# A graph convolution and a mixture of experts in one kernel: counting a batch in its own turn, and another order at the end

## The edit

The counting matmuls (`rank`) and the places (`places`) of a batch move from slot 0 of the next turn to slot 7 of its own, and the gate moves one slot ahead. The counts are held in bank 3 instead of bank 4, which the jobs' results also use; the wait for earlier results goes, and `convolve` waits until the counts were read. The turns with a single job are others; the number of jobs is the same. Behind the loop, the last batch's normalise, gate, count and send come ahead of most of the last two jobs; the results of these come behind the signal that all rows are routed, and the first step's features ahead of the lists. The weights of the first two fixed steps are loaded earlier. The late list is tested so that, when block 1 is empty, the blocks behind it are not tested.

```diff
-    JOBS_AT = {t: 1 if t < JT2 or t % 3 == 0 else 2 for t in range(JT, TURNS + 1)}
+    ONE_JOB = (31, 34, 37, 39, 43, 46, TURNS - 1)
+    JOBS_AT = {t: 1 if t < JT2 or t in ONE_JOB else 2 for t in range(JT, TURNS + 1)}
...
+        def rank_bank(b):
+            return bank[3] if b < NB - 1 else bank[4] if b < NB else bank[0]
... SP, behind the loop
-            job_rows_in(TURNS, 1)
             sp.wait_ge(S["agg_ps"], GROUPS)
...
+            sp.wait_ge(S["dist_ok"], NW)
+            load_weights(0, 0)
+            load_w1(1, 1)
+            job_rows_in(TURNS, 1)
             store_x1(NB)
...
             job_weights_in(TURNS, 1)
-            sp.wait_ge(S["w_in0"], 16 * NJ)
-            load_weights(0, 0)
-            sp.wait_ge(S["sent_t"], 16 * 2)
-            sp.wait_ge(S["out_x1"], 16 * (XB + 2))
-            sp.wait_ge(S["w_in1"], 32 * NJ)
-            load_weights(1, 1)
... each engine, the late list
-            with sp.Fori(0, LATE // 8) as blk:
-                with sp.If(need(sp, late(blk, 0, 0)) > 0):
...
+            with sp.If(need(sp, late(0, 0, 0)) > 0):
+                late_block(0)
+                with sp.If(need(sp, late(1, 0, 0)) > 0):
+                    with sp.Fori(1, LATE // 8) as blk:
+                        with sp.If(need(sp, late(blk, 0, 0)) > 0):
+                            late_block(blk)
... DVE, in a turn
-                        if t - 1 in BATCH_AT:
-                            places(BATCH_AT[t - 1], BW)
...
+                    if i == 5 and b is not None:
+                        gate_first(b, BW)
                     if i == 6 and b is not None:
-                        gate_first(b, BW)
-                    if i == 7 and b is not None:
                         gate_second(b, BW)
+                    if i == 7 and b is not None and t < TURNS - 1:
+                        places(b, BW)
             fix_column(NB)
-            if JOBS_AT[TURNS - 1] == 2:
-                job_results(TURNS - 1, 1)
+            residuals(NB, TW)
             job_features(TURNS, 0)
+            variances(NB, TW)
             places(NB - 1, BW)
-            residuals(NB, TW)
-            variances(NB, TW)
             norms(NB, TW)
-            job_results(TURNS, 0)
             gate_first(NB, TW)
-            job_features(TURNS, 1)
             gate_second(NB, TW)
             places(NB, TW)
-            job_results(TURNS, 1)
...
             first_steps(then)
+            job_features(TURNS, 1)
...
-            dve.sem_inc(S["routed"], 1)
+            with dve.Else():
+                ch[0] = at_branch
+                dve.sem_inc(S["routed"], 1)
+                job_results(TURNS, 0)
+                job_results(TURNS, 1)
...
+            feats(fixed(0))
             list_open()
             list_slice(0)
-            feats(fixed(0))
... PE
 def convolve(b, n):
...
+                    pe.wait_ge(S["cnt_ok"], min(b, NB - 1))
 def rank(b, n, jobs_done):
-                held = bank[4] if n == BW else bank[0]
+                held = rank_bank(b)
... PE, in a turn
                     if slot == 0:
-                        if t - 1 in BATCH_AT:
-                            rank(BATCH_AT[t - 1], BW, FIRST_JOB.get(t, 0))
...
+                    if slot == 7 and b is not None and t < TURNS - 1:
+                        rank(b, BW, 0)
                     if slot == 7 and JOBS_AT.get(t) == 2:
-                        down_job(t, 1, placed)
+                        down_job(t, 1, 0)
+            convolve(NB, TW)
             rank(NB - 1, BW, FIRST_JOB[TURNS])
-            convolve(NB, TW)
             turn_job(TURNS, 0)
+            turn_rows(NB, TW)
+            logits(NB, TW)
             up_job(TURNS, 0)
+            rank(NB, TW, 0)
+            turn_job(TURNS, 1)
             down_job(TURNS, 0, NB)
-            turn_rows(NB, TW)
-            turn_job(TURNS, 1)
-            logits(NB, TW)
             up_job(TURNS, 1)
-            rank(NB, TW, 0)
             down_job(TURNS, 1, NB)
```

More of the change, by code:

```diff
@@ L518, in _, with load_w1, load_w2, load_weights @@
                 sp.dma_start(xd[0:n, j, :], x[w * P:w * P + n, :]).then_inc(S[f"xd_in{j}"], 16)
-            def load_weights(e, j, small=False):
-                sp.dma_start(w1_sb[:, j, :, :], w1[bass.ds(e, 1), :, :].rearrange("o (k p) f -> p (o k) f", p=P)).then_inc(S[f"w_in{j}"], 16)
-                sp.dma_start(w2_sb[:, j, :, :], w2[bass.ds(e, 1), :, :].rearrange("o (t p) d -> p (o t) d", p=P)).then_inc(S[f"w_in{j}"], 16)
+            def load_w1(e, j):
+                sp.dma_start(w1_sb[:, j, :, :], w1[bass.ds(e, 1), :, :].rearrange("o (k p) f -> p (o k) f", p=P)).then_inc(S[f"xd_in{j}"], 16)
+            def load_w2(e, j):
+                sp.dma_start(w2_sb[:, j, :, :], w2[bass.ds(e, 1), :, :].rearrange("o (t p) d -> p (o t) d", p=P)).then_inc(S[f"xd_in{j}"], 16)
+            def load_weights(e, j):
+                load_w1(e, j)
+                load_w2(e, j)
             sp.wait_ge(S["near_idx_ok"], 1)
@@ L648, in _ @@
                 sp.wait_ge(S[f"sent{i}"], 16 * BW * (XB // 2))
+            sp.wait_ge(S["sent_t"], 16 * 2)
+            sp.wait_ge(S["out_x1"], 16 * (XB + 2))
             sp.wait_ge(S["routed"], 1)
-            for u in range(XSLOTS):
+            load_rows(fixed(0))
+            load_w2(1, 1)
+            for u in range(1, XSLOTS - 1):
                 load_rows(fixed(u))
             sp.dma_start(b2_rows, b2.rearrange("(o e) d -> o e d", o=1).to_broadcast([P, NE, D])).then_inc(S["b2_in"], 16)
+            sp.wait_ge(S["l1_ps"], FB2 * NJ)
+            load_rows(fixed(XSLOTS - 1))
             for u in range(NE):
@@ L656, in _, with late_block @@
                 step_loads(fixed(u), fixed(u + 2) if u + 2 >= NE else None, fixed(u + 4) if u + 4 >= NE else None)
-            with sp.Fori(0, LATE // 8) as blk:
-                with sp.If(need(sp, late(blk, 0, 0)) > 0):
[L659 to L662, removed]
+            def late_block(blk):
+                with sp.Fori(0, 2) as q:
+                    for i in range(4):
+                        with sp.If(need(sp, late(blk, q, i)) > 0):
+                            step_loads(late(blk, q, i), late(blk, q, i + 2), late(blk, q, i + 4))
+            with sp.If(need(sp, late(0, 0, 0)) > 0):
[4 more added lines that the diff above has]
+                            late_block(blk)
             for i in range(4):
@@ L771, in _ @@
             send(NB, (NB - 1) % 2)
-            if JOBS_AT[TURNS - 1] == 2:
-                scatter_job(TURNS - 1, 1)
-            scatter_job(TURNS, 0)
             pool.wait_ge(S["rows_ok"], NB + 1)
@@ L780, in _ @@
                     bounds_check=last_row, oob_is_err=False).then_inc(S["sent1" if s < BW else "sent_t"], 16)
-            scatter_job(TURNS, 1)
             pool.wait_ge(S["order_known"], 1)
@@ L786, in _ @@
             with pool.If(n_bad > 0):
+                scatter_job(TURNS, 0)
+                scatter_job(TURNS, 1)
                 def turn_of(step, frm, w, n):
@@ L847, in _ @@
                 put_turn(NW - 1, LAST, out[(NW - 1) * P:N, :])
+            with pool.Else():
+                scatter_job(TURNS, 0)
+                scatter_job(TURNS, 1)
             pool.wait_ge(S["routed"], 1)
-            pool.wait_ge(S["out_x1"], 16 * (XB + 2))
             def put_results(st):
@@ L864, in _, with late_block @@
             pool.wait_ge(S["tail_ok"], 2)
[L865 to L875, removed]
+            def late_block(blk):
+                with pool.Fori(0, 2) as q:
+                    for i in range(4):
+                        st = late(blk, q, i)
+                        with pool.If(need(pool, st) > 0):
+                            put_results(st)
+                            for t in range(2):
+                                m = i % 2 * 2 + t
+                                pool.wait_ge(S[f"out_done{m}"], 16 * JB[m // 2] + 16 + st.half * 16)
+                                pool.sem_inc(S["tick"], 1)
+            with pool.If(need(pool, late(0, 0, 0)) > 0):
+                late_block(0)
+                with pool.If(need(pool, late(1, 0, 0)) > 0):
+                    with pool.Fori(1, LATE // 8) as blk:
+                        with pool.If(need(pool, late(blk, 0, 0)) > 0):
+                            late_block(blk)
         @block.scalar
@@ L1018, in _ @@
                     job_bias(t, 0)
+                if JT <= t < TURNS:
                     job_relu(t, 0)
@@ L1026, in _ @@
                     feat_step(b, n)
-                if JOBS_AT.get(t) == 2:
+                if JOBS_AT.get(t) == 2 and t < TURNS:
                     job_bias(t, 1)
@@ L1030, in _ @@
                     exp_step(b, n)
+                if t == TURNS:
+                    job_relu(t, 0)
+                    job_bias(t, 1)
                 if JOBS_AT.get(t) == 2:
@@ L1056, in _, with late_block @@
             act.wait_ge(S["hid_ok"], FT * (NJ + NE))
[L1057 to L1067, removed]
+            def late_block(blk):
```

(58 more changed lines are left out.)

## What the kernel has to compute

```python
x = x + gnn(layernorm(x), r, W, y, edges)      # rows summed over 200,000 edges
h = layernorm(x)
probs = softmax(h @ gate_w + gate_b)
idx = argmax(probs); prb = probs[idx]
one_hot = jax.nn.one_hot(idx, E)
pos = (cumsum(one_hot, axis=0) * one_hot).sum(-1) - 1   # place of a node in its expert
kept = pos < C
buf = zeros(E, C, D).at[idx, pos].set(h, mode="drop")
y = relu(buf @ w1 + b1) @ w2 + b2
x = x + y[idx, pos] * (prb * kept)
```

## Baseline

| what | value |
|---|---|
| median of 3 runs | 2710.86 us (2706.59 to 2713.72) |
| profiled execution, its own time | 2714.21 us |
| its span | 2712.7 us |
| TensorE matmul busy | 2104.7 us (78%) |
| GpSimd busy | 1815.7 us (67%) |
| VectorE busy | 1189.1 us (44%) |
| TensorE busy from 1100 to 1600 us | 402.17 of 500, granted clock 0.79 |
| TensorE busy from 1600 to 2000 us | 366.47 of 400, granted clock 0.90 |
| TensorE busy from 2000 to 2450 us | 404.29 of 450, granted clock 0.94 |
| TensorE busy from 2450 to 2550 us | 71.09 of 100, granted clock 0.79 |

### Profiler output for the unedited kernel

The page is one execution under the profiler, slowest core; times in us unless marked ns, Lnnn a source line. Parts: engine busy times, 40 slices in busy tenths (PEclk is TensorE's granted clock), DMA queues, the critical chain, the costliest instruction groups (busy, mean ns, idle before and its releaser), DMA issues.

```text
span 2712.7 us, 37758 instructions
## 1 busy us (share of the span) xinstructions
PE 2104.7 (78%) x11022; PEld 1933.9 (71%) x11023; DVE 1189.1 (44%) x4175; ACT 468.7 (17%) x1200; POOL 1815.7 (67%) x1881
## 2 busy tenths in 40 slices
PE   2058777777777777777887998989988988998796
PEld 1038766766677676667777888888887878887685
DVE  8772222211121123433444455555654656654653
ACT  1361111100000001111111221212221221222121
POOL 6757777777777777777777767766677666761111
PEclk7575555555555566767888898988888999997898
DMA  9468566555564434445656556656666565665552
GB/s 260 119 186 237 163 174 170 155 165 166 158 171 140 128 113 125 142 136 173 185 183 205 187 188 214 211 188 205 216 192 209 187 215 189 204 192 159 183 203 70
DMA packets 286829, 479.18 MB, mean 177 GB/s; under 512 B 38881, under 2 KB 185601, under 8 KB 286542
## 3 DMA queue, kind: packets, MB, share of 16 engines
q0 software_dynamic: 90880, 245.83, 30.8%
q1 hardware_dynamic: 177902, 198.79, 23.3%
q10 hardware_dynamic: 17888, 32.67, 3.6%
HBM read 384.22 MB, written 97.54 MB: 178 GB/s over the span
## 4 chain that ended last, share of the span: by engine, by line
PE 54%; DVE 16%; POOL 15%; issue 11%; DMA 2%; DVEq 1%; ACT 0%; POOLq 0%; SPq 0%; ACTq 0%
PE bank L1983 22%; POOL arena L719 13%; PE bank L2065 10%; PE bank L2079 8%; PE bank L2010 4%; PE bank L2186 3%; PE bank L2197 3%; DVE arena L1352 2%; POOL arena L700 1%; DMA arena<-z_table,arena 1%; PE bank L1933 1%; DVE nodes L1363 1%; PE bank L2028 1%; DVEq L1357 1%; DVE arena L1143 1%
## 5 line engine op out<-in xcount | busy, mean ns | idle before, releaser
L719 POOL DMA_INDIRECT arena<-z_table,arena x1568 | 1513.6, 965 | 497.2 <-issue 491.4
L1983 PE MATMUL bank<-arena 128*128 128x96 f32 (+1 forms) x6272 | 1124.6, 358 | 324.4 <-issue 144.4
L1983 PEld LDWEIGHTS bank<-arena 128*128 128x128 f32 x6272 | 1090.6, 270 | 358.2 <-issue 211.0
L1363 DVE TENSOR_TENSOR nodes<-nodes,bank 128x192 f32 (+1 forms) x392 | 128.1, 327 | 1241.0 <-PE bank L1983 1184.7
L2065 PE MATMUL bank<-arena,nodes 128*128 128x256 f32 x1184 | 290.4, 407 | 37.8 <-DVE arena L1546 37.7
L2065 PEld LDWEIGHTS bank<-arena,nodes 128*128 128x128 f32 x1184 | 239.7, 206 | 78.2 <-DVE arena L1546 40.7
L2079 PE MATMUL bank<-nodes,early_block 128*128 128x256 f32 x1184 | 262.7, 380 | 0.0
L2079 PEld LDWEIGHTS bank<-nodes,early_block 128*128 128x128 f32 x1184 | 222.2, 190 | 28.7
L1007 ACT ACTIVATE early_block<-bank,early_block 128x256 f32<-128x256 f32 x296 | 124.2, 470 | 574.6 <-PE bank L2065 574.3
L1352 DVE TENSOR_TENSOR arena<-iota_b,arena 128x384 f32<-128x384 bf16 (+1 forms) x392 | 194.7, 497 | 0.3 <-issue 0.3
L734 POOL DMA_INDIRECT xs<-arena,send_idx x92 | 92.5, 1006 | 125.3 <-DVEq L1519 101.2
(11 more groups left out here) (334 smaller groups left out, 1777.6 us busy)
## 6 DMA issues: line engine op xcount, KB each, us to landing
nodes<-in_L_ffn_w SPq DMA_DIRECT2D x74, 1024.0 KB, 5.9
xs<-zeros ACTq DMA_DIRECT2D x124, 257.0 KB
arena<-z_table,arena POOLq DMA_INDIRECT x1568
arena<-in_L_ffn_w SPq DMA_DIRECT2D x22, 1024.0 KB, 6.7
nodes<-xs SPq DMA_DIRECT2D x37, 514.0 KB, 4.1
arena<-in_x SPq DMA_DIRECT2D x98, 128.0 KB
arena<-in_x SPq DMA_DIRECT2D x24, 512.0 KB, 5.2
out<-arena SPq DMA_DIRECT2D x24, 512.0 KB
```

Of the source, the lines that this page charges most:

```text
L719: nc.gpsimd.indirect_dma_start(gath[:, slot, t, :], None, z_table, bass.IndirectOffsetOnAxis(ap=idx_ring[:, half, s * GT + t:s * GT + t + ...
L1363: nc.vector.tensor_tensor(where, where, held[:, 0:KD * width].rearrange("p (k c) -> p k c", k=KD), ALU.add).then_inc(S["agg_added"], 1)
L1983: last = nc.tensor.matmul(held[:, k * width:(k + 1) * width], gath[:, slot, t, k * P:(k + 1) * P], panel(j, width)[:, t, :], start=(t == 0 ...
```

## Timing with the edit

Run time went up by 1.5%.

The changed kernel takes 2750.2 us (median of 6 runs, 2743.7 to 2754.18) against 2710.88 us before (6 runs). The ratio is 1.015, with a 95% interval of 1.0127 to 1.0173: slower by 39 us. The profiled execution has a span of 2748.8 us against 2712.7 us, 36.1 us more.

The account below looks back on a forecast made before the run. It took TensorE's own work to set the pace from about turn 30 to the end of the edge groups; 26 + 10 + 8 - 4 + 8 = 48 us off 2710.9 gave 2663 us, range 2640 to 2692.

Parts of the forecast that it names:

- 36 of its 48 us to the loop: Edge-group loop from turn 30: 26 us from the count's waits plus 10 us from spreading blocks.
- TensorE's own work sets the pace there: From about turn 30 to the end of the edge groups, only TensorE's standstills were held to count.
- shortened the loop by 26 us: Counting matmul, 1100 to 2460 us: 26 credited of 32.5 us waiting for earlier blocks' results and the choice of expert.
- Blocks spread over turns without a batch: Turns with neither batch nor second block: gather losses shrink; 10 us credited of 94.9 us lost to gathers.
- The choice should mostly be ready, or nearly: Count behind its own turn's last group: little waiting for the expert choice, which had cost 11.6 us in 5 waits.
- The forecast's own way to the slower side: Count waits 2.3 us for the choice in each of 23 batches, end gains nothing: about 2732 us; slower, chance 0.06.
- The 20.9 us of the count's waits for results: Counting matmul, 1100 to 2460 us: 11 waits for an earlier block's results in its bank, not needed in its own.
- 33.1, which the forecast had held to stay: TensorE's waits for block features in the edge groups: 33.1 us, expected to remain.
- 8 us less by the lists behind the features: Between last down product and first expert step: list work moves behind the first features, saving about 8 us.
- 4 us more for the last batch's chain: Last batch's chain ahead of the two blocks: TensorE idle while norms are made, about 4 us more.
- 8 us less for tests of empty blocks: Behind the last scatter, 20.0 us to the end: five or six fewer tests give some 8 us.

## Looking back

### Why the prediction was wrong

The main cause of the slowdown of 39 us is the new spread of the expert blocks over the turns, a part of the change that the forecast counted as a gain of 10 us. With the new spread and nothing else the kernel took 2742.36 us against 2706.08 us of before on the same chip; with the old spread put back the changed kernel fell from 2750.2 to 2717.96 us.

The forecast gave 36 of its 48 us to the loop, from the premise that TensorE's own work sets the pace there, so that a wait taken from it is time saved. That premise failed. With the old spread put back, the count in its own turn alone should have shortened the loop by 26 us; from turn 30 to the last addition it took 1022.9 us instead of 1011.3. In the changed kernel TensorE's waits in the loop sum to 133 us, before to 102 us: most of them are waits for what stands behind VectorE's work on the blocks, and that work stayed.

- **Blocks spread over turns without a batch: forecast 10 us less, measured some 17 us more.** The forecast argued that turns with neither batch nor second block lose time to gathers, and that filling them evens the load. The waits read as gathers did go (36.3 to 5.4 us from turn 30 on). But a turn with two blocks takes 57 to 60 us on the mean whether it carries a batch or not, and without a batch most of TensorE's stops there are waits for a block's passage through VectorE. The old spread had three turns with one block and no batch (43 to 50 us, mean 45.6); the new one has single blocks beside a batch (46 us at the prices of before) and two blocks with little else for TensorE to do while VectorE makes results. The same kinds of turns in the kernel before, with no block lost, took 2729.74 us against 2712.5.

- **A block lost: not in the forecast, 13 to 19 us.** Whether a block finds 256 rows of one expert depends on its turn. In turn 45 the fullest expert had 255 rows waiting for both blocks, so one block more than before ran on nothing, and a twelfth step of 14.3 us followed at the end. With the single block moved from turn 46 to 45 there were 11 steps and 2733.77 us instead of 2750.2. The forecast took blocks as work that only changes its place. The numbers to see this by are in the inputs, not in the trace.

- **"The choice should mostly be ready, or nearly" failed in the turns with one block.** The count behind the last group of its own turn waited 37.6 us for the choice in six turns, 4.9 to 7.0 us each, from turn 30 on, against 7.5 us in three turns before (over the whole run 51.0 us in 8 waits against 15.0 us in 6). VectorE makes a block's results, 7 us, ahead of the gate, and without a second block TensorE is through its last two groups in 4 us. With those results moved into the next turn the count waited 10.9 us and the kernel took 2733.35 us, 12 to 17 us less. The forecast's own way to the slower side named this wait and the direction was right, but it put 2.3 us on each of 23 batches: in turns with two blocks, where an up product stands between, the count did not wait at all, and in those with one it waited nearly three times as long.

- **The 20.9 us of the count's waits for results: the wait went, the time was not saved.** In its own bank the count waited for no results any more. But VectorE makes the next block's features (the copy that its up product reads) behind the same results, and TensorE came to that wait earlier: the up products waited 85.1 us for features instead of 33.1, which the forecast had held to stay, and 84.5 us with the old spread. Of the 52 us more, some 37 stand ahead of a turn's first block (4.9 us in 4 turns before, 42.4 us in 12 after), a few products behind the count's old place; that is more than the 20.9 us that went. Ahead of second blocks the order on VectorE is shown as the reason by one exchange: with the second block's features ahead of the first block's results the waits for features fell from 84.5 to 42.2 us, and the kernel with the old spread went from 1.0035 to 0.995 of before. For the first blocks it is read from the trace and no run tests it. The Trainium skill ("PSUM — Partial Sum Buffer", section "Engine vs sequencer instructions") calls VectorE's queue strict first in, first out; the trace agrees: the features' copy of 0.68 us ran at 1623.3 us, behind results that began at 1614.8, with the transposes done at about 1614.3.

- **The end was about right.** Forecast were 8 us less by the lists behind the features, 4 us more for the last batch's chain, and 8 us less for tests of empty blocks: 12 us together. The first two can be read apart: from the last down product to the first expert step it is 8.0 us instead of 17.8 (9.8 less), and from the last addition to the end of that product 59.8 us instead of 52.5 (7.3 more). The last scatter's end lies 14.4 us ahead of the end of the span (2734.38 to 2748.8) instead of 20.0, 5.6 us less. That makes 8 us together.

The two halves of the change, measured apart, sum to more than the whole: the new spread alone 36 us more, all the rest with the old spread 10 to 12 us more (a ratio of 1.0035; 2717.96 against 2706.08 us), 46 to 48 us against 39 for both. So they overlap by 7 to 9 us, and how they share that has not been taken apart.

### What to carry to other kernels

A wait that is taken away counts only if the next thing the engine needs does not stand behind the same work of the other engine: look for what the releasing engine does right after, before crediting it. When work is spread over turns, price each kind of turn from the trace first; the idle time of a light turn may be cheaper than what is put there. Where work is chosen at run time from what is ready, a new schedule may find nothing to do, so work out from the inputs whether it does.

### What the runs showed of the hardware that had not been expected

A stop of TensorE of 6 us costs more than its length. These are two stretches of the changed kernel from the busy time by stretch, with the granted clock behind the busy times: the one ends at the stop of 6.20 us in turn 33, the other is the up product behind it.

```profile
1600.00:1624.00 24.00, 17.87 (x119) 16.55 (x117) 11.76 (x41) 2.29 (x7) 17.82 (x19) 0.96 0.65 215
1624.00:1633.00 9.00, 8.94 (x31) 7.49 (x32) 3.84 (x19) 2.51 (x6) 6.87 (x8) 0.74 0.54 157
```

Cut finer, the granted clock was 1.00 (2.4 GHz) from 1612 to 1620 us, into the stop; 0.50 (1.2 GHz) from 1622 to 1628 us, at the end of the stop and over the first matmuls behind it; and 1.00 again from 1630 us. The 32 matmuls took 9.47 us, against 7.17 us in most places where no stop was ahead: 2.3 us more. Behind the six stops of 6.0 to 6.2 us in this kernel they took 9.27 to 9.89 us; behind those of 2.2 to 3.7 us anything from 7.17 to 10.21 us. Over the whole loop the granted clock hardly moved (0.90 against 0.91).

The tests of empty blocks behind the last scatter are dear: with five fewer (blocks 2 to 6) the time from there to the end of the span fell from 20.0 to 14.4 us. The changed kernel has a step more there. With 11 steps in both it fell from 20.0 to 13.1 us (the changed kernel with the old spread), with 12 in both from 18.8 us (the new spread in the kernel before) to 14.4: 0.9 to 1.4 us a test, an estimate, if nothing else in the rewritten list counts.
